# Two-layer adaptive convolution on Trainium2: one convolution tap behind each spread in the second layer, and the GpSimd pair sums sent back to back

## The edit

- The convolution follows the spreads at another distance. Each step now does the last five taps (4 to 8) of one output block, one behind each of the first spreads, and then the residual and the taps 0 to 3 of the next one (`LAG` is 2 for that one). The taps of the first kernel row wait for one step of the leaky ReLU less.
- The product of the filters for the next two steps (`filters`) moves from the start of an even step to the end of the odd step before it; its transposes (`turn_filters`) move from behind spread 5 to behind spread 3, and `turn_split`, which gives the next step its filters, from behind spread 8 to behind spread 5.
- ScalarE and VectorE take their parts of the filters in an order to match; the leaky ReLU and the normalisation go to the end of ScalarE's step.
- The last output block uses PSUM banks 1 and 3, not 4 and 5.
- GpSimd issues the DMA of a step's second pair right behind that of the first, ahead of the last add of the step before.

```diff
-LAG = 3
+LAG = 2
...
+        last_conv_ps = psum[:, 1:4:2, :]
...
+        def conv_bank(b):
+
+            return conv_ps if b + 1 < NB else last_conv_ps
...
             def residual(b):
-                if b:
+                if b < 0:
+                    return
+                if b and b + 1 < NB:
                     pe.wait_ge(out_done, b)
...
             def conv_tap(b, t):
                 if t == 0:
-                    residual(b)
+                    pe.wait_ge(y_done, b + 1)
+                if t == 3:
                     pe.wait_ge(y_done, b + 2)
...
+            filters(1)
             pe.wait_ge(sel_cf_done, 1)
             for i in range(NS):
-                b, f = i - LAG, i // 2 + 1
-                opens = i % 2 == 0 and f < NF
-                if opens:
-                    filters(f)
+                before, b, f = i - LAG - 1, i - LAG, i // 2 + 1
+                even = i % 2 == 0
                 spread_filter(i, 0)
+                conv_taps(before, 4)
                 spread_filter(i, 1)
-                conv_taps(b, 0, 1)
+                conv_taps(before, 5)
                 spread_filter(i, 2)
+                conv_taps(before, 6)
+                if even and f < NF:
+                    turn_filters(f)
                 spread_filter(i, 3)
-                conv_taps(b, 2, 3)
+                conv_taps(before, 7)
                 spread_filter(i, 4)
+                conv_taps(before, 8)
                 spread_filter(i, 5)
-                conv_taps(b, 4, 5)
-                if opens:
-                    turn_filters(f)
-                spread_filter(i, 6)
-                conv_taps(b, 6)
-                spread_filter(i, 7)
-                conv_taps(b, 7)
-                spread_filter(i, 8)
                 if i + 1 < NS:
                     turn_split(i + 1)
-                conv_taps(b, 8)
-            for b in range(NS - LAG, NB):
-                for t in range(TAPS):
-                    conv_tap(b, t)
+                spread_filter(i, 6)
+                residual(b)
+                conv_taps(b, 0)
+                spread_filter(i, 7)
+                conv_taps(b, 1, 2)
+                spread_filter(i, 8)
+                conv_taps(b, 3)
+                if not even and f + 1 < NF:
+                    filters(f + 1)
+            conv_taps(NB - 2, 4, 5, 6, 7, 8)
+            residual(NB - 1)
+            conv_taps(NB - 1, 0, 1, 2, 3, 4, 5, 6, 7, 8)
...
                 if more and even:
                     filt_keep(f)
+                    filt_square(f)
                 if more and not even:
                     filt_split(f)
                     filt_split_mid(f)
-                if i:
-                    leaky(i - 1)
-                if more and even:
-                    filt_square(f)
-                if i < len(NORM["act"]):
-                    normalise(i)
+                if i > LAG:
+                    final(i - LAG - 1)
                 if more and even:
                     filt_sqrt(f)
                     filt_epsilon(f)
                 if i + 1 < NS:
                     stack_keep(i + 1)
-                if i >= LAG:
-                    final(i - LAG)
+                if i:
+                    leaky(i - 1)
+                if i < len(NORM["act"]):
+                    normalise(i)
...
                 tap(i, 1)
-                tap(i, 2)
                 if more and not even:
                     split_residue(f)
+                tap(i, 2)
                 tap(i, 3)
                 if more and not even:
                     split_last(f)
                 tap(i, 4)
+                if more and even:
+                    square_sum(f)
                 tap(i, 5)
                 add(i, 5)
                 tap(i, 6)
+                if more and even:
+                    filter_reciprocal(f)
                 tap(i, 7)
                 if more and even:
-                    square_sum(f)
+                    filter_normalise(f)
                 tap(i, 8)
-                if more and even:
-                    filter_reciprocal(f)
-                if more and even:
-                    filter_normalise(f)
...
                 if i < NS:
                     sum_pair(i, 0)
+                    sum_pair(i, 1)
                 if i:
                     add_pair(i - 1, 2)
                 if i < NS:
-                    sum_pair(i, 1)
                     add_pair(i, 0)
```

More of the change, by code:

```diff
@@ L527, in residual @@
                         r0 = SR * b + 2 + 2 * h
-                        mm = pe.matmul(conv_ps[C * h:C * h + C, s, :], ident32_sb[C * s:C * s + C, C * s:C * s + C],
+                        mm = pe.matmul(conv_bank(b)[C * h:C * h + C, s, :], ident32_sb[C * s:C * s + C, C * s:C * s + C],
                                        E[C * s:C * s + C, r0:r0 + 2, 1:1 + W], start=True, stop=False)
@@ L542, in conv_tap @@
                         r0 = SR * b + 2 * h + dy
-                        mm = pe.matmul(conv_ps[C * h:C * h + C, s, :], wconv_sb[C * s:C * s + C, t, :],
+                        mm = pe.matmul(conv_bank(b)[C * h:C * h + C, s, :], wconv_sb[C * s:C * s + C, t, :],
                                        Y[C * s:C * s + C, r0:r0 + 2, dx:dx + W],
@@ L792, in final @@
                     act.wait_ge(stored[b % OSLOTS], 32 * (b // OSLOTS))
-                act.activation(stage[:, b % OSLOTS], conv_ps, ACT.Identity, bias=bconv_c).then_inc(out_done, 1)
+                act.activation(stage[:, b % OSLOTS], conv_bank(b), ACT.Identity, bias=bconv_c).then_inc(out_done, 1)
             act.dma_start(mlpc[:, :], mlp).then_inc(mlp_in, 16)
@@ L869, in _ @@
                     stack_keep(i + 1)
-                if i >= LAG:
-                    final(i - LAG)
+                if i:
+                    leaky(i - 1)
+                if i < len(NORM["act"]):
+                    normalise(i)
             leaky(NS - 1)
-            for b in range(NS - LAG, NB):
+            for b in range(NB - 2, NB):
                 final(b)
```

## The computation

```python
def _L1_conv_ref(x, Ws, bs, W1, b1, W2, b2, std_ch, Wc, bc):
    def _filter_norm_spatial(f):
        m = f.mean(axis=1, keepdims=True)
        s = f.std(axis=1, keepdims=True, ddof=1)
        return (f - m) / (s + EPS) * STD_SPATIAL
    def _ddf_mul(x, cf, sf):
        xp = jnp.pad(x, ((0, 0), (0, 0), (PAD, PAD), (PAD, PAD)))
        out = jnp.zeros_like(x)
        for t in range(K * K):
            u, v = (t // K, t % K)
            patch = xp[:, :, u:u + H, v:v + W]
            out = out + patch * cf[:, :, t, None, None] * sf[:, t:t + 1, :, :]
        return out
    ...
    out = _ddfpack(x, Ws, bs, W1, b1, W2, b2, std_ch)
    out = jnp.where(out >= 0, out, NEG_SLOPE * out)
    out = conv_general_dilated(out, Wc, (1, 1), 'SAME')   # 3x3, 64 -> 64 channels
    out = out + bc[None, :, None, None]
    return x + out * RES_SCALE
```

## The kernel as it stood

| | before |
|---|---|
| time, median of 3 | 856.09 us |
| time of the profiled execution | 855.47 us |
| span of the slowest core in it | 853.7 us |
| TensorE busy (matmul) | 709.3 us, 83% |
| VectorE busy | 646.7 us, 76% |
| GpSimd busy | 649.1 us, 76% |
| ScalarE busy | 492.6 us, 58% |
| mean granted TensorE clock, slowest core | 0.931 |
| line 1031 on VectorE (products), x264 | 307.3 us busy, 59.6 us idle ahead of it |
| line 543 on TensorE (convolution), x2304 | 282.3 us busy |
| line 1242 on GpSimd (adds of pairs), x99 | 248.2 us busy |

### Its profile

The page is one execution under the profiler, slowest core; times in us unless marked ns, Lnnn a source line. Parts: engine busy times, 40 slices in busy tenths (PEclk is TensorE's granted clock), DMA queues, the critical chain, the costliest instruction groups (busy, mean ns, idle before and its releaser), DMA issues.

```text
span 853.7 us, 19739 instructions; the slowest of 8 cores (847.8 to 853.7 us)
## 1 busy us (share of the span) xinstructions
PE 709.3 (83%) x7951; PEld 367.9 (43%) x7951; DVE 646.7 (76%) x758; ACT 492.6 (58%) x1051; POOL 649.1 (76%) x453
## 2 busy tenths in 40 slices
PE   5788888888888877356988998899889988898886
PEld 2576676676667666112233332333233333333332
DVE  0667676767776775698798989888888888888950
ACT  2899999999999996324243434343534353324221
POOL 2277787888888786268789888988898889888880
PEclk9699998999999998555999999999999999999999
DMA  8633333344432120056568676867686768676762
GB/s 220 198 102 102 101 115 101 105 122 133 124 104 63 53 65 15 12 99 120 114 137 168 136 156 136 170 136 155 137 169 137 155 137 167 138 156 137 159 138 55
DMA packets 32724, 105.56 MB, mean 124 GB/s; under 512 B 4355, under 2 KB 4858, under 8 KB 30714
## 3 DMA queue, kind: packets, MB, share of 16 engines
q0 software_dynamic: 14256, 51.12, 31.9%
q1 hardware_dynamic: 18090, 52.97, 22.2%
q10 hardware_dynamic: 288, 0.21, 0.1%
HBM read 36.13 MB, written 16.78 MB: 62 GB/s over the span
## 4 chain that ended last, share of the span: by engine, by line
PE 31%; DVE 27%; ACT 20%; issue 13%; POOL 6%; DMA 2%; SPq 0%; DVEq 0%; ACTq 0%; POOLq 0%
DVE work L1031 12%; PE bank L543 12%; ACT work L690 6%; ACT work L664 5%; PE bank L446 4%; DVE bank L1031 4%; PE bank L528 4%; POOL work L1192 3%; PE bank L515 3%; DVE work L1039 3%; ACT work L793 2%; PE bank L479 2%; PE bank L378 2%; ACT work L671 2%; DMA image<-in_x 2%
## 5 line engine op out<-in xcount | busy, mean ns | idle before, releaser
L1031 DVE TENSOR_TENSOR work<-bank,image 128x1024 f32<-128x1024 f32 (+1 forms) x264 | 307.3, 1201 | 59.6 <-PE bank L515 59.5
L1242 POOL TENSOR_TENSOR work<-work 128x1024 f32<-128x1024 f32 (+1 forms) x99 | 248.2, 2507 | 61.6 <-DVE work L1039 58.3
L543 PE MATMUL bank<-image,l1c 64*64 64x512 f32 x2304 | 282.3, 594 | 0.0
L446 PE MATMUL bank<-work 128*64 128x128 f32 (+1 forms) x2304 | 152.7, 282 | 19.5 <-ACT work L690 19.5
L515 PE MATMUL bank<-work,sel_sf 54*64 54x512 bf16 x1170 | 112.6, 406 | 54.7 <-DVE work L1031 25.5
L446 PEld LDWEIGHTS bank<-work 128*64 128x64 f32 x2304 | 129.8, 147 | 53.1 <-ACT work L690 34.7
L690 ACT ACTIVATE work<-work 128x1024 f32<-128x1024 f32 x128 | 134.4, 1050 | 14.1 <-DVE work L910 7.1
L1192 POOL TENSOR_TENSOR work<-l0c,work 128x1024 f32<-128x1024 f32 x45 | 106.5, 2367 | 28.1 <-ACT work L684 22.2
L543 PEld LDWEIGHTS bank<-image,l1c 64*64 64x64 f32 x2304 | 83.2, 133 | 99.7 <-issue 84.5
L910 DVE TENSOR_TENSOR work<-l0c,bank 128x1024 f32<-128x1024 f32 x83 | 99.1, 1210 | 28.7 <-PE bank L446 27.5
L515 PEld LDWEIGHTS bank<-work,sel_sf 54*64 54x64 bf16 x1170 | 32.2, 107 | 187.1 <-DVE work L1031 93.3
(11 more groups left out here) (116 smaller groups left out, 847.4 us busy)
## 6 DMA issues: line engine op xcount, KB each, us to landing
work<-work POOLq DMA_DIRECT2D x96, 512.0 KB, 4.8
out<-work SPq DMA_DIRECT2D x64, 256.0 KB, 4.1
image<-in_x SPq DMA_DIRECT2D x15, 1024.0 KB, 7.7
work<-in_xt SPq DMA_DIRECT2D x51, 256.0 KB, 3.5
work<-in_xt SPq DMA_DIRECT2D x17, 288.0 KB, 4.5
image<-in_x SPq DMA_DIRECT2D x4, 256.0 KB, 6.2
work<-work POOLq DMA_DIRECT2D x3, 256.0 KB, 3.6
l1c<-in_l_const SPq DMA_DIRECT2D x1, 571.5 KB
```

The costliest lines, as they stand in the source:

```text
L446: mm = pe.matmul(low_ps[m % 2][C * s:C * s + C, out_lo:out_hi], xt_sb[:, NG * q + j, s, :], moving[s][:, lo:hi], start=(j == 0), stop=(j = ...
L543: mm = pe.matmul(conv_ps[C * h:C * h + C, s, :], wconv_sb[C * s:C * s + C, t, :], Y[C * s:C * s + C, r0:r0 + 2, dx:dx + W], start=False, s ...
L1031: dve.tensor_tensor(dst.rearrange("p (r w) -> p r w", w=W), spread.rearrange("p (r w) -> p r w", w=W), E[:, r0:r0 + rows_of(i), dx:dx + W] ...
L1242: pool.tensor_tensor(a, a, prod[DMA_PAIRS[k][0]][:, 0:n], ALU.add).then_inc(pool_done, 1)
```

## A guess before measuring

It took hand-offs to set the pace, no engine being full, with GpSimd's loop as the next limit. 856 us less 25 (1.6 us off each of 15.5 pairs of steps) less 4 at the end gave 827 us, range 813 to 846.

## Measured

The kernel needs nearly the same time, 0.28% more.

The changed kernel takes 857.57 us (median of 14 runs) against 855.53 us: a ratio of 1.0028, 95% interval 1.0018 to 1.0037. The forecast was 827 us. Some executions have a die at a lower granted clock and take longer (two of the 14 of before took over 901 us): the medians here are over all executions, the ratios leave the slow ones out. The page of the kernel after shows core 3, the slowest of its execution, with a span of 855.7 us.

What follows compares the result with a forecast made beforehand.

Steps and rivals of the forecast that it cites:

- VectorE waited for TensorE's spreads: VectorE's lost time ahead of line 1031, all for spreads: 3.3 us per two steps, the most the change can give.
- the forecast left 0.5 us: Spreads 6, 7 and 8 and the filters at the odd step's end: some 0.5 us of waits expected to remain.
- GpSimd's loop through a DMA: Pair adds, DMA issue, last add, next first pair's landing: 13.5 us per step, 26.6 to 27 in two with overlap.
- the DMA's term in that loop: In GpSimd's loop, the DMA of the next step's first pair must land before the next pair add: 4.7 us.
- The way to slower that the forecast named: Second pair's DMA holds GpSimd's queue, shares DMA engines: pair adds wait 0.5 us more per step, 868 us; slower by over 2%: 0.04.
- The tail: At the end, five of 18 taps move into the step and the last residual waits for no store: estimated 4 us.
- The forecast's steps: Two steps took 28.37 us at full granted clock; 1.6 us off each pair, times 15.5 pairs: 25 us.

## Afterwards

### Why the prediction was wrong

**The main cause.** The change moved the copy of a finished output block to the middle of the step, and with it its 512 KB of stores, into the moment in which GpSimd sends two accumulating DMAs of 512 KB. The second of these, sent 0.6 us behind the first, landed 9.0 us after its issue. Before, pair sums landed in 4.8 us in the median. GpSimd adds its result, does the last add, and only then can send the next: 9.06 + 2.37 + 2.36 us and 0.8 us of issue and gaps is a loop of 14.6 us, longer than the 14.1 us of a step before. With the stores held until the second pair had landed, and nothing else changed, the kernel took 837.7 us instead of 857.6. With a quarter of the stores' bytes it took 835.9 us (ratio to before 0.978).

**How the 9.0 us divide.** The second pair's DMA, medians over all eight cores from 420 to 780 us: sent about 3 us behind the first with no store in flight it landed in 4.9 us (the kernel before). Sent within 0.7 us of the first with no store in flight it took 7.1 us (58 sends of the run with held stores). Sent 2.9 us behind the first with stores in flight it took 7.3 us (the changed kernel with GpSimd's order as before). With both it took 8.9 us. So each of the two costs about 2 us, and holding the stores takes one of them away.

**What was right.** VectorE waited for TensorE's spreads, and the new order ended over half of that. From 417.4 to 788.4 us such waits were 42.4 us before. With the stores held until the first pair had landed, at a granted clock of 1.00, they were 18.6 us:

```profile
DVE work L1044 <- PE bank L522: 18.6, 27, 1.0
```

That is about 1.4 us per two steps, where the forecast left 0.5 us. (The 12.1 us of the changed kernel itself are less because VectorE waits for GpSimd there.) It was also foreseen that GpSimd's loop through a DMA would be the next limit.

**The step that failed** is the DMA's term in that loop. The forecast took 4.7 us, the landing time that the rows of before showed, for the first pair's DMA, and got 13.3 to 13.5 us a step. The first pair's DMA did land in 4.7 us (the send at 612.37 us), but it was not the one that closed the loop. That was the second pair's, which the sum left out, and it took 9.0 us. The 4.7 us was a figure of transfers that had the DMA engines nearly to themselves. In the kernel before, the output copy ended at 604.96 us and the first pair was sent at 608.08 us. After, the copy ended at 613.78 us and the pairs were sent at 612.4 and 612.95 us. The diff said so: the copy of the output block moved ahead of the copy of the filters in ScalarE's order, and the convolution that releases it now ends behind spread 4, counted from 0. Where the stores went in time was not worked out. In the sum that meant 8.1 us more over the 32 steps in place of 25 less.

**Stores and sums together.** The Trainium skill, "DMA: Bandwidth & Descriptors", section "Issuing engines are not separate DMA queues", says that transfers started by different engines run on the same 16 DMA engines and interleave. By that rule, the trace agrees: stores issued by SyncE and sums issued by GpSimd delayed each other, the stores from 4.1 to 7.6 us and the sums from 4.8 to 5.8 us in the median.

**The way to slower that the forecast named** had this mechanism in it: the second pair's DMA shares the engines with stores and the first pair. Its price, 0.5 us a step, was twice the 0.25 us measured over the 32 steps (14.37 against 14.12 us), and near the 0.4 us once the loop had closed (14.58 against 14.19 us). A result slower by over 2% got a chance of 0.04, and one within 2% a chance of 0.20. Both were too low for a mechanism that had been written down and for which the moments of the stores could have been read.

**The tail** was forecast to give 4 us and gave 7.4: from the start of the last add to the end 16.6 us instead of 24.0. The forecast moved five of the 18 taps behind the last step into it, but the diff moves four: taps 4 to 8 of the last block but one and all nine of the last stay behind. The last block no longer waits for the copy of the one before it and follows those taps at once, as the chain after shows (x48 is six taps, the first of them still of the step; x8 the residual; x72 nine taps):

```profile
836.35 5.27 PE bank L551 x48
841.62 0.86 PE bank L535 x8
842.47 7.77 PE bank L551 x72
850.25 0.02 issue
850.27 1.11 ACT work L805
```

**GpSimd's new order** puts the second pair right behind the first, which is one of the two parts of the 9.0 us. Yet putting the old order back alone is no cure: the kernel was slower still, 877.9 us, since the third pair's add then stood in the same loop (15.3 us). Alone on the kernel before it took 858.9 us. With the stores held, both orders take the same, 839.3 us with the old one and 837.7 us with the new one.

**Where the forecast time was.** With the stores held until the first pair had landed, and clocks of 0.97 to 1.00 in the steps, one execution took 822.6 us, below the forecast 827. In most executions of the kernels without the collision two or more cores had the lower clock, 0.90 in the steps where it was profiled, and then TensorE, busy for 28.18 us of 28.37, set about 838 us. The forecast's steps went by the clock of 1.00 that rows of the kernel before showed.

**What stays open** is why the mean clock was 0.90 on some cores and 1.00 on others (in the run with a quarter of the stores, both on one die), and what the step would be with the two sends apart, the third pair's add out of the loop and the stores held: no run tried that.

### What to carry to other kernels

When a change moves the operation that releases a transfer, write down when each transfer goes out before and after, and lay them over those already under way: a landing time read from the old profile holds only for the old neighbours. Ask it above all of a DMA that lies in a closed loop, since there each microsecond comes back in every step. A store that has slack, as these had, can be held by one wait. And look at head, steps and tail apart: here 7.4 us gained at the end nearly hid 8.1 us lost in the steps.

### What the runs showed that was not expected

- The granted clock costs nothing where TensorE has slack, and much where it has none. In the changed kernel's profiled execution cores 6 and 7 were granted 0.92 and 0.91 in the steps, and took 850.1 and 852.2 us, among cores at 1.00 that took 847.3 to 855.7 us. With a quarter of the stores, a core at 0.90 took 832.9 us and one at 1.00 817.7 us. The 0.90 is a mean over stretches that take turns: with held stores, core 7 was granted 0.81 from 430 to 441 us, 0.96 from 442 to 456 us and 0.81 from 457 to 469 us. So a faster kernel can bring in a limit that the old profile doesn't have: all 8 cores of before had 1.00 in the steps.
- One and the same add on GpSimd measured 2.36 us by itself, 2.66 us behind one DMA issue and 3.02 us behind two, in the records of this case. Spans on this engine are rough, and what part of that is real wasn't tried.
